# An eight-core graph kernel: warm-up products in three parts, and the last tile's sum, scaling and store divided anew

## The diff under test

The warm-up's single run of 40 products becomes three runs of 40, 14 and 17, which start when the identity is there, when the first half of row block 0 has landed, and when its mask is made. VectorE copies `r_turned` in step 2 of its loop instead of step 1, and the small store of it is issued one load later. In layer 3, ScalarE copies the first half of a turned block ahead of one `x3_high`. The last value product is divided at column 384 instead of 256. For the last tile, VectorE subtracts the mean as soon as it is known, then VectorE scales and SyncE stores columns 0 to 255, while ScalarE scales columns 256 to 511 and issues their store itself. Two semaphores are merged into others that count the same events.

```diff
@@ -49,7 +49,9 @@
 
 TRIED = ((8, 2), (9, 3))
 
-WARM_UP = 40
+WARM_UP = (40, 14, 17)
+
+STORES = OWN + 1
 
 RESIDENT = 7
 
@@ -59,6 +61,8 @@
            ((10, 0, 2, 13), (10, 2, 6, 14)))
 
 T_BANKS, CI_BANK = (4, 5), 2
+
+END_PARTS = (slice(0, 384), slice(384, D))
 
 CHECK_UNITS = tuple((n,) for n in range(12)) + ((12, 13), (14, 15))
 
...
@@ -409,7 +413,7 @@
                             sp.dma_start(plain_slot(i), a["adj"][i * P:(i + 1) * P, i * P:N]).then_inc(arrived, 16)
                         else:
                             sp.dma_start(turned_slot(i), a["adjT"][i * P:(i + 1) * P, i * P:N]).then_inc(arrived, 16)
-                if n == SLOTS + 2:
+                if n == SLOTS + 3:
 
                     sp.wait_ge(S("r_turned"), 1)
                     sp.dma_start(rows_dram[0].rearrange("o (k p) -> (o k) p", p=P), r_turned)\
@@ -439,9 +443,10 @@
             sp.wait_ge(S("rows_made"), OWN * OWN)
             sp.dma_start(wv_raw, a["W_vT"].rearrange("(k p) d -> p k d", p=P)).then_inc(S("wv_in"), 16)
             sp.dma_start(bv_raw, a["b_v"]).then_inc(S("bv_in"), 16)
-            for i in range(OWN):
-                sp.wait_ge(S("out_made"), i + 1)
-                sp.dma_start(out[i * P:(i + 1) * P, :], att[i]).then_inc(out_stored, 16)
+            sp.wait_ge(S("out_made"), 1)
+            sp.dma_start(out[0:P, :], att[0]).then_inc(out_stored, 16)
+            sp.wait_ge(S("out_made"), 2)
+            sp.dma_start(out[P:2 * P, 0:D // 2], att[1][:, 0:D // 2]).then_inc(out_stored, 16)
 
         @block.gpsimd
         def _(pool):
...
@@ -700,8 +705,8 @@
                         high_of(t_pair, "t_sum", "t_high", n)
                 if m == OWN:
                     xT_out(0)
+                    turned(m + 1, 0)
                     x3_high(1)
-                    turned(m + 1, 0)
                     turned(m + 1, 1)
                     xT_out(m - 1)
                 else:
@@ -744,12 +749,22 @@
                 act.activation(attT[i][:, K4 * h:K4 * (h + 1), :], mem.bank16(attT_bank[n])[:, 0:K4, :], ACT.Copy)\
                     .then_inc(S("attT"), 1)
 
+            def finished_part():
+
+                half = att[OWN - 1][:, D // 2:D]
+                act.wait_ge(S("centred"), 1)
+                act.wait_ge(S("rstd"), T + CT + OWN)
+                act.activation(half, half, ACT.Copy, scale=g).then_inc(S("out_half"), 1)
+                act.wait_ge(S("out_half"), 1)
+                act.dma_start(out[P:2 * P, D // 2:D], half).then_inc(out_stored, 16)
+
             attended_early(0)
             attended_early(1)
             for i in range(OWN):
                 att_high(i)
                 attT_out(i, 0)
                 attT_out(i, 1)
+            finished_part()
 
         @block.vector
         def _(dve):
@@ -883,7 +898,7 @@
             v1_low(0)
             for k in range(1, T):
                 b_rows(k)
-                if k == 1:
+                if k == 2:
                     dve.wait_ge(S("r_psum"), 1)
                     dve.tensor_copy(r_turned, psum[0:T, HT - 1, 0:P]).then_inc(S("r_turned"), 1)
                 v1_low(k)
...
@@ -1343,7 +1358,7 @@
                 if b == 0:
                     dve.wait_ge(S("own_x3"), i + 1)
                     dve.wait_ge(S("att_low"), i + 1)
-                half = slice(D // 2 * b, D // 2 * (b + 1))
+                half = END_PARTS[b]
                 dve.wait_ge(S("values"), b + 2)
                 dve.scalar_tensor_tensor(att[i][:, half], psum[:, (6 + i, last_pv_bank[i])[b], half], 0.0,
                                          h3buf[i][:, half], ALU.max, ALU.add).then_inc(S("h4_made"), 1)
@@ -1356,6 +1371,15 @@
             def finished(i):
                 dve.wait_ge(S("rstd"), T + CT + i + 1)
                 dve.tensor_scalar(att[i], att[i], mv[:, 0:1], g, ALU.subtract, ALU.mult).then_inc(S("out_made"), 1)
+
+            def centred(i):
+                dve.wait_ge(S("aggr"), T + CT + i + 1)
+                dve.tensor_scalar(att[i], att[i], mv[:, 0:1], None, ALU.subtract).then_inc(S("centred"), 1)
+
+            def finished_part(i):
+                dve.wait_ge(S("rstd"), T + CT + i + 1)
+                dve.wait_ge(S("centred"), 1)
+                dve.tensor_scalar(att[i][:, 0:D // 2], att[i][:, 0:D // 2], g, None, ALU.mult).then_inc(S("out_made"), 1)
 
             attended(0)
             own_x3(0)
@@ -1373,15 +1397,18 @@
             dve.wait_ge(S("good_sum"), 1)
             dve.tensor_scalar(flag[0:1, 0:1], psum[0:1, 2, 0:1], T - 0.5 / P, None, ALU.is_lt).then_inc(S("flag"), 1)
             summed_half(1, 1)
-            finished(1)
+            centred(1)
+            finished_part(1)
 
         @block.tensor
         def _(pe):
             jump_ahead(pe)
 
             pe.wait_ge(S("ident_f"), 1)
-            for n in range(WARM_UP):
-                pe.matmul(psum[:, 0, 0:2 * P], ident[:], mem.mean_matrix[:].bitcast(FP16), start=True, stop=True)
+            for count, (name, value) in zip(WARM_UP, (("ident_f", 1), ("first_half", 16), ("B_made", 1))):
+                pe.wait_ge(S(name), value)
+                for n in range(count):
+                    pe.matmul(psum[:, 0, 0:2 * P], ident[:], mem.mean_matrix[:].bitcast(FP16), start=True, stop=True)
 
 
             def filler(n, i, first, end, till):
...
```

More of the change, by code:

```diff
@@ L1233, in pT_half_out @@
                 i, c = UNITS[n]
-                dve.wait_ge(S("pT_half_psum"), 2 * (n - EARLY) + h + 1)
+                dve.wait_ge(S("pT_psum"), EARLY + 2 * (n - EARLY) + h + 1)
                 dve.tensor_copy(pT[i][:, h, CJ * c:CJ * (c + 1), :].rearrange("p j c -> p (j c)"),
                                 mem.bank16(pT_half_bank[n - EARLY][h])[:, 0:CJ, :].rearrange("p j c -> p (j c)"))\
-                    .then_inc(S("pT_half"), 1)
+                    .then_inc(S("pT_made"), 1)
             def pT_out(n):
@@ L1651, in turn_p_half @@
                                         p_pair[i][:, h, (CJ * c + j) * P:(CJ * c + j + 1) * P], ident[:])
-                last.then_inc(S("pT_half_psum"), 1)
+                last.then_inc(S("pT_psum"), 1)
             def weigh_last(n, part):
                 i, c = UNITS[n]
-                pe.wait_ge(S("pT_half"), 2 * (n - EARLY) + part + 1)
+                pe.wait_ge(S("pT_made"), EARLY + 2 * (n - EARLY) + part + 1)
                 for j in range(CJ * c, CJ * (c + 1)):
@@ L1778, in _ @@
             pe.wait_ge(S("good"), 1)
-            pe.wait_ge(S("pT_half"), 2 * OWN)
+            pe.wait_ge(S("pT_made"), EARLY + 2 * OWN)
             pe.matmul(psum[0:1, 2, 0:1], good_all, mem.mean_matrix[:, 0:1], start=True, stop=True)\
@@ L3000, in gnn_stack @@
         with nc.body("another_try"):
-            nc.sync.wait_ge(out_stored, 16 * OWN)
+            nc.sync.wait_ge(out_stored, 16 * STORES)
             mem.clear_sems()
             structured(nc, mem, a, x2_dram, rows_dram, out, flag, out_stored, *TRIED[1])
-            nc.sync.wait_ge(out_stored, 2 * 16 * OWN)
+            nc.sync.wait_ge(out_stored, 2 * 16 * STORES)
             with nc.If(unfit(nc, flag) > 0):
```

## What the kernel has to compute

```python
def L0(x, Coefficient2, A):             # Coefficient2 = A = adj
    adj = adjacent_mat((A + A.T) * 0.5) # d^-1/2 (A + I) d^-1/2
    return (Coefficient2 @ adj) @ x
...
def L3(x, adj, W_q, b_q, W_k, b_k, W_v, b_v):
    q, k, v = x @ W_q.T + b_q, x @ W_k.T + b_k, x @ W_v.T + b_v
    z = (q @ k.T) / sqrt(512) * adj
    z = where(z == 0, -10000, z)
    return relu(softmax(z, axis=1) @ v)

x = layernorm(x + L0(x, adj, adj))      # x: 2048 x 512, adj: 2048 x 2048
x = layernorm(x + L1(x, adj, ...))
x = layernorm(x + L2(x, adj, ...))
x = layernorm(x + L3(x, adj, ...))
```

## The kernel as it stood

| | before |
|---|---|
| time, median of 3 runs | 378.58 us (378.37 to 379.09) |
| time of the profiled execution | 379.31 us |
| its span, slowest core (core 7) | 376.2 us |
| TensorE busy | 360.1 us (96%) |
| VectorE busy | 274.2 us (73%) |
| ScalarE busy | 169.5 us (45%) |
| share of TensorE in the chain that ended last | 72% |
| `first_block` on TensorE | 13.1 to 19.2 us |
| last product ends, last scaling ends | 371.0 us, 373.8 us |

### Profiler output for the unedited kernel

How to read it: one execution, slowest core, us unless ns; L and a number is a source line. 1 busy time by engine, 2 the same in 40 slices (tenths; PEclk the granted TensorE clock), 3 DMA queues, 4 the chain that set the end, 5 groups by cost and what they waited for, 6 DMA issues and landing times.

```text
span 376.2 us, 5494 instructions; the slowest of 8 cores (373.9 to 376.2 us)
## 1 busy us (share of the span) xinstructions
PE 360.1 (96%) x2059; PEld 178.4 (47%) x2059; DVE 274.2 (73%) x556; ACT 169.5 (45%) x228; POOL 75.3 (20%) x139
## 2 busy tenths in 40 slices
PE   6698999999999999999999999999998999999994
PEld 4233444344444444444444445554455757555542
DVE  1476766569988648899988767896568867497684
ACT  3565567533252613565654344423435354342440
POOL 6222322320000004022321121101247323101001
PEclk9699999999999999999999999999999999999998
DMA  6999999990035553667544304014546940000001
GB/s 156 331 297 309 331 321 338 331 338 38 0 106 195 182 169 105 177 173 231 153 106 139 122 28 140 29 36 134 189 148 223 306 144 28 3 0 2 0 3 57
DMA packets 16349, 57.54 MB, mean 153 GB/s; under 512 B 2217, under 2 KB 3009, under 8 KB 13250
## 3 DMA queue, kind: packets, MB, share of 16 engines
q1 hardware_dynamic: 12530, 45.12, 39.0%
q0 software_dynamic: 1344, 7.87, 6.1%
q10 hardware_dynamic: 2448, 4.20, 2.9%
HBM read 52.45 MB, written 4.73 MB: 152 GB/s over the span
## 4 chain that ended last, share of the span: by engine, by line
PE 72%; ACT 8%; DMA 6%; DVE 5%; POOL 5%; issue 3%; SPq 0%; ACTq 0%; POOLq 0%; DVEq 0%
PE psum L1435 37%; PE psum L1535 13%; DMA arena<-in_adj 6%; ACT big L563 5%; PE psum L1468 3%; PE psum L1622 3%; POOL small L481 2%; PE psum L1416 2%; PE psum L1405 2%; PE psum L1660 1%; PE psum L1596 1%; PE psum L1585 1%; PE psum L1674 1%; PE psum L1552 1%; POOL small L480 1%
## 5 line engine op out<-in xcount | busy, mean ns | idle before, releaser
L1435 PE MATMUL psum<-big 128*128 128x512 f16 x744 | 165.4, 379 | 0.0
L1435 PEld LDWEIGHTS psum<-big 128*128 128x128 f16 x744 | 71.9, 98 | 83.1
L1535 PE MATMUL psum<-big 128*128 128x512 f16 x256 | 58.7, 379 | 0.8 <-ACT big L663 0.8
L1416 PE MATMUL psum<-big 128*128 128x512 f16 x210 | 47.9, 380 | 2.1 <-DVE big L790 1.8
L1535 PEld LDWEIGHTS psum<-big 128*128 128x128 f16 x256 | 24.2, 98 | 26.8 <-issue 1.0
L494 POOL TENSOR_SCALAR small<-small 128x1 f32<-128x1 f32 x16 | 11.2, 697 | 118.7 <-DVE small L924 118.7
L1416 PEld LDWEIGHTS psum<-big 128*128 128x128 f16 x210 | 19.5, 98 | 29.7 <-DVE big L790 8.0
L611 ACT ACTIVATE arena<-psum,small 128x512 f32<-128x512 f32 x16 | 11.0, 689 | 47.0 <-PE psum L1468 47.0
L563 ACT ACTIVATE big<-arena 128x2048 f32<-128x2048 f32 x15 | 28.5, 1897 | 2.2 <-DMA arena<-in_adj 2.2
L790 DVE SCALAR_TENSOR_TENSOR big<-arena,small,big 128x512 f16<-128x512 f32 x16 | 12.0, 750 | 20.5 <-ACT big L569 20.5
L575 ACT ACTIVATE big<-arena,small 128x512 f16<-128x512 f32 x16 | 11.5, 722 | 34.0 <-DVE arena L810 26.3
(11 more groups left out here) (258 smaller groups left out, 483.5 us busy)
## 6 DMA issues: line engine op xcount, KB each, us to landing
arena<-in_adj SPq DMA_DIRECT2D x16, 1024.0 KB, 8.8
arena<-in_x SPq DMA_DIRECT2D x16, 256.0 KB, 9.2
x_scratch<-arena ACTq DMA_DIRECT2D x16, 256.0 KB, 4.2
arena<-in_adj SPq DMA_DIRECT2D x3, 512.0 KB, 6.8
arena<-row_scratch SPq DMA_DIRECT2D x1, 1024.0 KB, 11.7
arena<-in_adjT SPq DMA_DIRECT2D x1, 1024.0 KB, 11.9
big<-in_L_w SPq DMA_DIRECT2D x1, 1024.0 KB, 13.6
arena<-in_W_k SPq DMA_DIRECT2D x1, 1024.0 KB, 7.3
```

The costliest lines, as they stand in the source:

```text
L1416: last = pe.matmul(psum[:, j, :], B[:, k, j * P:(j + 1) * P], v1[:, k, h, :], start=(k == 0 and h == 0), stop=(k == T - 1 and h == 1), ski ...
L1435: last = pe.matmul(psum[:, bank(s), :], B[:, k, i * P:(i + 1) * P], v[:, k, h, :], start=(k == first and h == 0), stop=(k == T - 1 and h = ...
L1535: last = pe.matmul(psum[:, bank(THIRD + t), :], b_turned(t, k), v3[:, k, h, :], start=(k == 0 and h == 0), stop=(k == T - 1 and h == 1), s ...
```

## Timing with the edit

The edit cost 0.70% of the run time.

The changed kernel takes 381.38 us (median of 6 runs, 380.98 to 382.48) where the kernel before takes 378.81 us in the same comparison (6 runs, 378.37 to 379.25): a ratio of 1.0070, 95% interval 1.0057 to 1.0084. It is 2.6 us slower. The spans of the eight cores in the profiled executions, which took 379.31 us before and 381.88 us after, have a mean of 375.1 us before and 377.4 us after.

A forecast was written before the change was run, and what follows sets the result against it. Adjacency loads and the ScalarE, GpSimd, VectorE chain bound it until 81 us, then TensorE. 378.58+0.6-0.5+0.2 = 378.9 us (clock falls) or 378.58-0.8-0.5+0.2 = 377.5 (holds); it said 378.5, range 377.3 to 379.7.

The forecast's parts named there:

- The three-part warm-up lets the first block run at full clock, 3.1 us, and VectorE's wait goes: Start: first block takes about 3.1 us instead of 6.11, ending near 16.5; VectorE's 3.03 us wait for `r` vanishes.
- the 0.8 us that this was to bring if the clock held: First stage, until 81 us: with TensorE's clock kept, earlier masks and loads end the stage 0.8 us early, at most.
- The late copy leaves TensorE idle about 4.8 us, and the clock falls, with a chance of 0.6: Start, before TensorE's first filler: the copy ends near 21.7, TensorE idles about 4.8 us, its clock falls; chance 0.6.
- the two cases (378.9 and 377.5): Whole kernel: 378.9 us if TensorE's clock falls in the gap after the first block, 377.5 if it holds.
- If the clock falls, TensorE ends the stage 0.6 us late: First stage: next 16 products cost some 3 us more, TensorE falls 4.5 us behind, stage ends 0.6 late.
- its strongest way to the slower side: First stage: slow TensorE holds back VectorE, loads start 3 us late, stage ends 1.5 late: 379.8 us; slower 0.26.
- The swapped order gives 0.5 us back: Middle: TensorE waits once, 0.8 us, for ScalarE's turned blocks; swapping ScalarE's order should give 0.5 us back.
- The division at 384 ends 0.4 us later: End: the 384-column part comes 0.6 us later than one of 256; the last 128 columns still end 0.4 later.
- Subtracting beside the root and halving scale and store gives 0.2 back: End: subtracting beside the root and scaling half a tile on each engine gives 0.2 us back; end in all plus 0.2.

## Review

### Why the prediction was wrong

The kernel became 2.6 us slower (381.38 against 378.81 us); forecast was 378.5, from 377.3 to 379.7. **The main cause is the new place of the copy of the turned `r`.** TensorE's first filler product has to wait for that copy, so TensorE stands idle for 3.7 to 4.9 us, its granted clock falls to 0.50, row block 1 takes up to 5.7 instead of 3.2 us, and the backlog holds up VectorE and through it the loads: the first stage ends 1.8 us later (82.1 against 80.3 us, mean of the cores). With the copy put back alone it ended at 80.5 us and the loss was halved (ratio 1.0034 instead of 1.0070); the mean span of the cores was then 376.0 us, against 375.9 for the kernel before on that chip. With the copy still late but TensorE kept busy in the gap by products of zeros, the clock stayed at 1.00 and the stage ended at 81.0 us (ratio 1.0018). The lateness needs the early first block to do its full harm: with the copy moved alone and the single warm-up kept, four of the eight cores lost the clock and the kernel lost 1.1 us; with the three-part warm-up and the late copy, all eight lost it and the kernel lost 1.8. The new end is a second, smaller cause, 0.6 us.

- *The three-part warm-up lets the first block run at full clock, 3.1 us, and VectorE's wait goes.* Right: 3.18 us, and no wait. But of the 0.8 us that this was to bring if the clock held, at most half came: with the copy put back the clock held on seven of eight cores, and the stage ended at 80.5 us, within the 80.3 to 80.8 of the kernels with the old warm-up; the mean spans of all runs leave room for about 0.4 us.
- *The late copy leaves TensorE idle about 4.8 us, and the clock falls, with a chance of 0.6.* The gap was about right (3.7 to 4.9 us, 4.88 on the slowest core), and so was the fall, which came on all eight cores. A chance of 0.6 looks low: in the kernel before, TensorE stood idle for the same 4.88 us ahead of the first block, which then ran at a granted clock of 0.50. The time given, 378.5, lay between the sums of the two cases (378.9 and 377.5) instead of with the likelier one.
- *If the clock falls, TensorE ends the stage 0.6 us late.* This is the step that failed: it measured 1.8. The sum followed TensorE's own work until 81 us and left out that VectorE waits for the first filler sum before it frees a buffer. VectorE waited 2.0 to 4.3 us there, and no DMA packet started for 0.8 to 3.2 us, depending on the core; the three cores with the longest lulls (2.9 to 3.2 us) were also the last to end the stage (82.6 to 83.3 us). The prediction had this chain as its strongest way to the slower side, at 1.5 us late and 379.8; it belonged in the sum of the case in which the clock falls, where TensorE was itself put 4.5 us behind.
- *The swapped order gives 0.5 us back.* It gave at most 0.1. TensorE's wait of 0.8 us for ScalarE went, waits for VectorE grew from 0.2 to 0.6 us, and the time from the end of the first stage to the first turning of the attended rows, 281.4 us, stayed the same. A wait of one engine was counted as time of the whole chain.
- *The division at 384 ends 0.4 us later.* Right: with all of the new end but the division at 256, the last stretch took 9.25 instead of 9.67 us.
- *Subtracting beside the root and halving scale and store gives 0.2 back.* It cost 0.2 instead: the end as a whole is 0.6 longer, not 0.2. GpSimd's first step of the root took 0.44 us beside VectorE's subtraction instead of 0.22, and ScalarE's half of the scaling took 0.51 us, so that the last scaling ended no sooner after the root than before (0.60 us against 0.58), and the span ended 2.4 us after that in both kernels, although each store was half as large.

With these sizes the sum is 1.8 + 0.0 + 0.6 = 2.4 us in the trace, where the spans differ by 2.3 on average; the times differ by 2.6. One thing stays open: by the times the new end alone cost 1.1 us (interval 0.4 to 1.9), by the trace 0.6 and by the spans of all its runs 0.5; with the copy put back alone the times say 1.3 us and the spans 0.1. What differs lies outside the spans of the cores, and no run shows what it is.

The Trainium skill, "TensorE: Matmul & The Clock Gate", section "HAM oscillation — how this bites in real kernels", describes this pattern: while TensorE waits its clock is throttled, and the next burst of work starts cold. The trace agrees, with 0.50 behind the gap of 4.88 us. What this costs here is shown by the runs above: 2.5 us more for the products of row block 1 on the slowest core (5.64 instead of 3.19), and 1.8 us at the end of the stage.

### What to carry to other kernels

Here a warm-up paid only up to the next gap: it brought the first block to full clock, and behind a gap of 3.7 to 4.9 us the clock was gone again on every core. Before products are added in front of a block, look at what TensorE waits for behind it, and don't move its releaser back: the copy came 3.6 us later than with its old place in the same kernel (20.4 against 16.8 us). Where a late engine feeds one that frees buffers, price the backlog at the load that it delays, not at the late engine's own spare time. Dividing a last product unevenly helps only if the consumer of the large part is done when the small part comes; here 0.5 us of scaling for another tile stood between them.

### What the runs showed of the hardware that was not expected

- In one execution of the kernel before with the copy moved alone, four cores lost the clock around gaps in TensorE's work of 1.9, 2.4, 2.9 and 5.2 us, and the other four kept it through gaps of 3.2 to 3.5 us. So a gap's length alone doesn't tell, and the longest span was that of a core that had lost it.
- Zeros were enough to keep the clock: with 32 products that had zeros as the moving operand in the gap it stayed at 1.00 from 16 to 28 us.
- GpSimd's operation on 128 x 1 elements took 0.44 us on every core while VectorE's 128 x 512 fp32 subtraction ran, and 0.22 us without it. The Trainium skill, "GPSIMD Engine Reference", section "1. Specifications", says that GpSimd's SBUF interfaces are shared with VectorE, with contention where VectorE's instruction is in a 2-port perf mode or has two SBUF inputs. The doubling would fit that; no run here shows the mode of the subtraction or tells this cause from another.
